# Chunked row loads of 4, 4, 8, 8, 8 tiles, constant products ahead of the first rows, and a straight-line threshold search

**Profile.** How to read it: one execution, slowest core, us unless ns; L and a number is a source line. 1 busy time by engine, 2 the same in 40 slices (tenths; PEclk the granted TensorE clock), 3 DMA queues, 4 the chain that set the end, 5 groups by cost and what they waited for, 6 DMA issues and landing times.

```text
span 767.0 us, 15174 instructions
## 1 busy us (share of the span) xinstructions
PE 567.9 (74%) x3725; PEld 423.0 (55%) x3725; DVE 511.2 (67%) x1910; ACT 402.5 (52%) x1481; POOL 386.0 (50%) x562
## 2 busy tenths in 40 slices
PE   4999999999999989518999289999996101004991
PEld 2677777777777767408999144555554100004781
DVE  3675655576667676657888389999996677203781
ACT  1677777777776766415666246777775100002450
POOL 2354433334565447562555286777776000573774
PEclk9999999999999999958999689999998555555996
DMA  9999993000000000012222400000000000112330
GB/s 329 351 257 248 250 254 75 2 1 1 8 15 9 2 8 20 18 43 59 71 65 58 109 1 1 1 0 0 0 0 1 0 0 0 39 53 61 94 100 18
DMA packets 68800, 50.30 MB, mean 66 GB/s; under 512 B 4696, under 2 KB 65883, under 8 KB 68480
## 3 DMA queue, kind: packets, MB, share of 16 engines
q1 hardware_dynamic: 64192, 41.03, 22.0%
q0 software_dynamic: 4544, 8.54, 3.4%
HBM read 18.45 MB, written 32.01 MB: 66 GB/s over the span
## 4 chain that ended last, share of the span: by engine, by line
PE 39%; DVE 26%; issue 13%; ACT 9%; POOL 6%; DMA 4%; DVEq 2%; SPq 0%; POOLq 0%; ACTq 0%
PE bank L523 6%; DVE num L1366 5%; PE bank L685 5%; PE bank L590 5%; POOL sorted L435 5%; PE bank L693 5%; PE bank L527 4%; PE bank L603 3%; PE bank L555 3%; PE bank L546 3%; ACT pT L852 2%; ACT pr L846 2%; DVE geT L1448 2%; DMA xr<-sorted 2%; ACT pr L844 2%
## 5 line engine op out<-in xcount | busy, mean ns | idle before, releaser
L413 POOL TENSOR_TENSOR pr<-pr,rden 128x256 f32<-128x256 f32 x64 | 39.8, 621 | 146.4 <-DVE rden L1083 144.7
L1074 DVE CUSTOM_DVE_ANT_0 sneg<-bank,cf 128x128 f32<-128x128 f32 (+1 forms) x256 | 76.3, 353 | 48.7 <-PE bank L546 46.4
L435 POOL DMA_INDIRECT sorted<-xt,slots x64 | 63.5, 992 | 80.3 <-DVE slots L1288 62.9
L927 ACT ACTIVATE fnT<-bank 128x128 f32<-128x128 f32 x78 | 22.2, 285 | 130.8 <-PE bank L678 130.8
L844 ACT ACTIVATE pr<-sneg,mneg 128x128 f32<-128x128 f32 x128 | 50.4, 394 | 70.5 <-DVE mneg L1074 70.4
L472 POOL TENSOR_TENSOR arena<-ph,lv 128x1024 f32<-128x1024 f32 x32 | 62.5, 1952 | 28.2 <-DVE ph L1340 28.2
L523 PE MATMUL bank<-nT,wqkv_sb 128*128 128x256 f32 x256 | 71.9, 405 | 0.8 <-ACT nT L879 0.8
L678 PE MATMUL bank<-cf,fn 128*128 128x128 f32 x78 | 24.1, 310 | 64.9 <-DVE fn L1033 63.9
L741 PE MATMUL bank<-arena,cf 128*128 128x512 f32 x128 | 67.7, 612 | 1.8 <-POOL arena L472 1.6
L590 PE MATMUL bank<-pT,vv 128*64 128x256 f32 (+1 forms) x512 | 55.7, 339 | 17.2 <-ACT pT L852 14.1
L685 PE MATMUL bank<-fnT,arena 128*128 128x128 f32 x468 | 68.4, 284 | 0.0
(11 more groups left out here) (217 smaller groups left out, 1428.4 us busy)
## 6 DMA issues: line engine op xcount, KB each, us to landing
sorted<-pad SPq DMA_DIRECT2D x8, 2112.0 KB, 23.4
sorted<-pad SPq DMA_DIRECT2D x2, 2574.0 KB, 25.1
xr<-sorted SPq DMA_DIRECT2D x78, 66.0 KB, 1.9
w_sb<-in_w SPq DMA_DIRECT2D x1, 4624.0 KB, 14.0
xt<-in_x SPq DMA_DIRECT2D x4, 512.0 KB, 8.7
w_sb<-in_w SPq DMA_DIRECT2D x1, 2048.0 KB, 17.8
xt<-x_mid SPq DMA_DIRECT2D x4, 512.0 KB, 5.9
sorted<-xt,slots POOLq DMA_INDIRECT x64, 2.3
```

The lines of the kernel that those rows point to most:

```text
L435: pool.indirect_dma_start(dst, bass.IndirectOffsetOnAxis(ap=slots[:, t:t + 1].bitcast(u32), axis=0), xt[:, t, :], None).then_inc(rs("scatt ...
L1074: ins = dve.tensor_tensor_reduce(sneg[:, h % 4, tb:2 * tb + 1, :].rearrange("p n s -> p (n s)"), Sb[h % 2][:, tb * P:(2 * tb + 1) * P], ma ...
```

**Old kernel.**

- time, median of 3 runs: 774.7 us (772.63 to 774.74)
- time of the profiled execution: 769.39 us
- its span: 767.0 us
- TensorE matmul busy: 567.9 us, 74% of the span
- VectorE busy: 511.2 us, 67%
- ScalarE busy: 402.5 us, 52%
- GpSimd busy: 386.0 us, 50%
- chain that ended last: PE 39%, DVE 26%, issue 13%, ACT 9%, POOL 6%, DMA 4%

**Reference program.**

```python
x = L0_attn_x
x = x + _L0_attn_ref(_layernorm(x), Wqkv, Wo)          # softmax attention, 8 heads of 64, causal, sinusoidal positions
x = x + _L0_ffn_ref(_layernorm(x), W1, b1, W2, b2, Wr, br)   # 8 experts, hidden 512, each token to its best expert
x = x + _L1_attn_ref(_layernorm(x), w_attn, w_proj)    # causal linear attention, 16 heads of 8, elu + 1 features
x = x + _L1_ffn_ref(_layernorm(x), Wg, W1, W2)         # 8 experts, hidden 256
...
def _L1_ffn_ref(x, Wg, W1, W2):                        # the routing that the threshold search serves
    cap = max(1, T // E)                               # 512 tokens for each expert
    probs = jax.nn.softmax(xt @ Wg, axis=-1)
    pT = probs.T
    _, top_idx = jax.lax.top_k(pT, cap)
    sel = jnp.zeros((E, T), dtype=bool).at[jnp.arange(E)[:, None], top_idx].set(True)
    masked = jnp.where(sel, pT, -jnp.inf)
    assigned = sel.any(axis=0)
    tok2exp = jnp.where(assigned, jnp.argmax(masked, axis=0), jnp.argmax(pT, axis=0))
```

**Modification.** The four chunks of 8 tiles become five, of 4, 4, 8, 8 and 8 tiles, in the first load and in the reload, with the statistics of the second to the fifth placed one step each. TensorE multiplies a constant tile 24 times into a bank that is free, before the first rows; it waits for the projection's weights only after the rows were turned. The cast of the constants to bf16 comes after the first normalised rows. The 15 search rounds are written out without a loop, and the candidates of the next round are prepared (16 of them, in `follow`) while TensorE sums the counts, so that choosing the survivor gives the next candidates directly.

```diff
 CAP = NTOK // E
 LN_EPS = 1e-5
 LA_EPS = 1e-6
+CUTS = (0, 4, 8, 16, 24, 32)
+NCH = len(CUTS) - 1
 CH = 8
-NCH = NT // CH
 MAXT = NT + E - 1
 RING = 6
 ROW = D + 4
...
         lgT = sb("lgT", [P, 2 * P])
         geT = sb("geT", [P, 3, 2 * P])
         flagsT = sb("flagsT", [P, 2, 2 * P])
-        thr = sb("thr", [P, 1], i32)
         cand = sb("cand", [P, 4], i32)
         counts = sb("counts", [P, 4], bf16)
-        passed = sb("passed", [P, 4])
+        passed = sb("passed", [P, 4, 4])
+        follow = sb("follow", [P, 4, 4], i32)
         need = sb("need", [P, E])
 
         xr = sb("xr", [P, RING, ROW])
...
         search = sem("search")
         pool_passed, dve_passed, act_passed = sem("pool_passed"), sem("dve_passed"), sem("act_passed")
         yb_ready = sem("yb_ready")
+        warm_ready = sem("warm_ready")
         rows_known = sem("rows_known")
 
         l_red, l_eps, l_rec = sem("l_red"), sem("l_eps"), sem("l_rec")
...
         @block.sync
         def _(sp):
             def load_x(c, src, sems):
-                sp.dma_start(xt[:, CH * c:CH * (c + 1), 0:D], src[:, CH * c:CH * (c + 1), :]).then_inc(sems[c], 16)
+                sp.dma_start(xt[:, CUTS[c]:CUTS[c + 1], 0:D], src[:, CUTS[c]:CUTS[c + 1], :]).then_inc(sems[c], 16)
             load_x(0, x_tiles, loaded_x)
             sp.dma_start(cf[:, :], consts).then_inc(loaded_c, 16)
             sp.dma_start(wqkv_sb[:, :], wqkv).then_inc(loaded_a, 16)
...
         @block.gpsimd
         def _(pool):
 
+            pool.memset(ohb[:, :, :], 1.0).then_inc(warm_ready, 1)
             pool.memset(pad[:, :], 0.0).then_inc(pool_const, 1)
             pool.memset(tile0[:, :, :], 1.0).then_inc(pool_const, 1)
             pool.memset(one8[:, :], 1.0).then_inc(pool_const, 1)
...
 
             def rstd_chunk(n):
 
-                tiles = slice(CH * (n % NCH), CH * (n % NCH + 1))
+                tiles = slice(CUTS[n % NCH], CUTS[n % NCH + 1])
                 pool.wait_ge(stats_done, n + 1)
                 pool.tensor_scalar(ve[:, tiles], mv[:, tiles, 1], LN_EPS, None, ALU.add).then_inc(ve_known, 1)
                 pool.tensor_copy(xt[:, tiles, MEAN], mv[:, tiles, 0])
                 pool.wait_ge(ve_known, n + 1)
-                pool.tensor_tensor(xt[:, tiles, RSTD], ve[:, tiles], halves[:, 0:CH], ALU.pow).then_inc(rstd_known, 1)
+                pool.tensor_tensor(xt[:, tiles, RSTD], ve[:, tiles], halves[:, 0:tiles.stop - tiles.start], ALU.pow).then_inc(rstd_known, 1)
                 if n >= NCH:
 
                     pool.wait_ge(rstd_known, n + 1)
...
                 late = pr[:, h2, 1:3, :].rearrange("p h n s -> p h (n s)")
                 pool.tensor_tensor(late, late, bc(rows[:, 1, :, None], [P, 2, 2 * P]), ALU.mult).then_inc(S["scaled"], 1)
 
-            early = [(1, 0), (1, 2), (2, 0)]
+            early = [(0, 2), (1, 0), (1, 2), (2, 0)]
 
             def attention(b, u, turn):
                 for j in range(NPAIR):
...
 
         @block.tensor
         def _(pe):
-            pe.wait_ge(loaded_c, 16)
-            pe.wait_ge(loaded_a, 16 * 2)
-            pe.wait_ge(pool_const, 15)
-
 
             def g_wait(b, use):
 
...
                 if tb == TB - 1:
                     mm.then_inc(S["proj_full"], 1)
 
+            pe.wait_ge(warm_ready, 1)
+            for _ in range(24):
+                pe.matmul(Sb[0][:, 0:E * NT], ohb[:, 0:4, :].rearrange("p e t -> p (e t)"),
+                          ohb[:, :, :].rearrange("p e t -> p (e t)"), start=True, stop=True)
+            pe.wait_ge(loaded_c, 16)
+            pe.wait_ge(pool_const, 15)
+
             for b in range(2):
                 wait(pe, S["n_ready"], b + 1)
                 for tb in range(TB):
                     mm = pe.transpose(Mb[:, (TB * b + tb) * P:(TB * b + tb + 1) * P], n_tok[:, b, tb, :], ident_f)
             mm.then_inc(S["nt_ps"], 2)
+            pe.wait_ge(loaded_a, 16 * 2)
             for n in range(6):
                 front(0, 0, n)
 
...
             for c in range(2):
                 mm = pe.transpose(bank[5][:, c * P:(c + 1) * P], by_token[:, c * P:(c + 1) * P], ident_f)
             mm.then_inc(rs("p_turned", 1), 1)
-            with pe.Fori(0, ROUNDS // 3) as m:
-                for j in range(3):
-                    wait(pe, rs("ge_ready", 1), 3 * m + j + 1)
-                    pe.matmul(Cb[:, 0:4], same_b, counts[:, :], start=True, stop=True).then_inc(rs("cnt_ps", 1), 1)
+            for n in range(ROUNDS):
+                wait(pe, rs("ge_ready", 1), n + 1)
+                pe.matmul(Cb[:, 0:4], same_b, counts[:, :], start=True, stop=True).then_inc(rs("cnt_ps", 1), 1)
             wait(pe, rs("f_ready", 1), 1)
             for f in range(2):
                 for c in range(2):
...
             def linear_attention(i, k4, turn):
                 u = k4 % 2
                 if within(i, 0, NT):
-                    if isinstance(i, int) and i in (0, CH):
-                        act.wait_ge(shift_known, 1 if i == 0 else NCH)
+                    if isinstance(i, int) and i in CUTS[0:3]:
+                        act.wait_ge(shift_known, (1, 2, NCH)[CUTS.index(i)])
                     wait_apart(act, l["t_ps"], i - 1, act_passed) if not isinstance(i, int) else wait(act, l["t_ps"], i - 1)
                     act.activation(ln[:, u, :], xt[:, bass.ds(i, 1), 0:D].rearrange("p o d -> p (o d)"), ACT.Identity,
                                    bias=shift[:, bass.ds(i, 1)], scale=xt[:, bass.ds(i, 1), RSTD]).then_inc(l["n"], 1)
...
 
             def stats_chunk(n, loaded):
 
-                tiles = range(CH * (n % NCH), CH * (n % NCH + 1))
+                tiles = range(CUTS[n % NCH], CUTS[n % NCH + 1])
                 dve.wait_ge(loaded[n % NCH], 16)
                 for t in tiles:
                     last = dve.bn_stats(stats[:, t, :], xt[:, t, 0:D])
...
             dve.wait_ge(rstd_known, 1)
 
 
-            dve.wait_ge(loaded_c, 16)
-            dve.tensor_copy(cb[:, :], cf[:, :])
             dve.wait_ge(pool_const, 15)
 
             def norm_rows(b, u):
...
 
             norm_rows(0, 0)
             norm_rows(1, 1)
+            dve.wait_ge(loaded_c, 16)
+            dve.tensor_copy(cb[:, :], cf[:, :])
             dve.wait_ge(loaded_a, 16 * 2)
             for use in range(4):
                 add_pos(0, 0, use)
 
-            early = [(0, 3), (1, 1), (1, 3)]
+            early = [(0, 1), (0, 3), (1, 1), (1, 3)]
 
             def attention(b, u, turn):
                 for j in range(NPAIR):
...
                     if j == 1 and within(b, 2, B + 2):
                         route_stats(b - 2, u)
                     if j == 2 and within(b, 0, B - 2):
-                        if isinstance(b, int) and b == 2:
-                            dve.wait_ge(rstd_known, NCH)
+                        if b in (0, 2):
+                            dve.wait_ge(rstd_known, 2 if b == 0 else NCH)
                         norm_rows(b + 2, u)
                     if isinstance(b, int) and (b, j) in early:
                         stats_chunk(early.index((b, j)) + 1, loaded_x)
...
             dve.wait_ge(rs("p_turned", 1), 1)
             link(dve.tensor_copy(lgT[:, :], bank[5][:, 0:2 * P]))
             dve.memset(counts[:, :], float(2 * P))
-            link(dve.memset(thr[:, :], 0))
-
-            def search_round(n, done):
-
-                def step(ins, j):
-                    ins.then_inc(search, 1)
-                    dve.wait_ge(search, done + j)
-                step(dve.tensor_tensor(cand[:, :], bits_sb[:, bass.ds(n, 1), :].rearrange("p o j -> p (o j)"),
-                                       bc(thr[:, 0:1], [P, 4]), ALU.bitwise_or), 1)
+            link(dve.tensor_copy(cand[:, :], bits_sb[:, 0, :]))
+
+
+            def search_round(n):
+
                 for j in range(3):
                     ins = dve.tensor_scalar(geT[:, j, :], lgT[:, :], cand[:, j:j + 1].bitcast(fp32), None, ALU.is_ge,
                                             ALU.add, accum_out=counts[:, j:j + 1])
                 ins.then_inc(rs("ge_ready", 1), 1)
+                if n + 1 < ROUNDS:
+                    link(dve.tensor_tensor(follow[:, :, :], bc(bits_sb[:, n + 1, :, None], [P, 4, 4]),
+                                           bc(cand[:, None, :], [P, 4, 4]), ALU.bitwise_or))
+                else:
+                    link(dve.tensor_copy(follow[:, :, :], bc(cand[:, None, :], [P, 4, 4])))
                 dve.wait_ge(rs("cnt_ps", 1), n + 1)
-                step(dve.scalar_tensor_tensor(out=passed[:, :], in0=Cb[:, 0:4], scalar=float(CAP),
-                                              in1=cand[:, :].bitcast(fp32), op0=ALU.is_ge, op1=ALU.mult), 2)
-                step(dve.tensor_reduce(thr[:, :].bitcast(fp32), passed[:, :], AX.X, ALU.max), 3)
-            with dve.Fori(0, ROUNDS // 3) as m:
-                for j in range(3):
-                    search_round(3 * m + j, 9 * m + 3 * j)
```

(6 more changed lines are left out.)

**Estimate beforehand.** The prediction took three stages, each bound by a dependent chain and not by the sum of the work: start -4.5, reload -0.5, search -5.2 us. Together -10.2 us, from 774.7 to 764.5 us, with a range of 759 to 770.

**After the run.** The edit saved 1.5% of the run time.

The changed kernel takes 761.57 us (median of 4 runs, 759.43 to 763.93) where the kernel before takes 773.66 us (median of 4, 771.88 to 774.74). The ratio is 0.9847, with a 95% interval of 0.9808 to 0.9886: 12.1 us, or between 8.8 and 14.9 us, faster. Forecast were 764.5 us and a range of 759 to 770.

A forecast was written before the change was run, and what follows sets the result against it.

The forecast's parts named there:

- Its stages: Start, reload and search, each bound by a dependent chain: -4.5, -0.5 and -5.2 us, in sum -10.2 us.
- The search, forecast at 5.2 us: Threshold search: the candidate operation and its link leave each round, 15 at about 0.25 us, plus 5 boundaries at about 0.3.
- five loop boundaries: Threshold search: VectorE sits idle for 0.44 us before the candidate operation at a loop boundary; about 0.3 us saved at each.
- The start, forecast at 4.5 us: First load to first projections: about 3 us from shorter chunks and the cast, about 2 from products of constants; together -4.5 us.
- The shorter chunk: Kernel start: four tiles halve the statistics (-0.8), shorten the power by roughly 0.7, load and aggregation by about 0.7 together.
- late weights: First projections: the products of constants save less than about 2 us if the projection's weights land late.
- its two parts, 3 and 2: Kernel start: about 3 us from four tiles and the moved cast, about 2 more from the products of constants.
- the one on the products of constants: First four projections: TensorE starts cold, 2.07 us against 1.03 later; constant products bring the short durations, saving about 2 us.
- That the attention waits for no absolute time: Attention behind the start: it waits for no absolute time, so the start's -4.5 us should reach the end.
- The reload, forecast at 0.5 us: Reload: the shorter chunk gives about 2 us, one more chunk's 2.3 us on busy VectorE takes nearly all back; -0.5 us.
- The forecast way to a slower kernel: Start, both attentions, search: waiting for weights, VectorE stalls of 2 to 3 us each, 0.3 us per round; about 778 us; slower 0.02.

**Why the prediction was right, and in which steps it missed.**

The kernel became faster, by 12.1 us where 10.2 were forecast, and the time lay in the forecast range. The main cause is the shorter threshold search, 4.6 us, together with an earlier start of the attention, 2.8 us. With TensorE's clock held up at the end of the attention in both kernels, the whole change is worth 7.7 us (with idle stretches of TensorE there filled by products of constants, 768.89 us before and 761.22 us after): 4.6 us are the search's stretch, 2.8 us the earlier first scores, and the reload adds nothing. The medians of the spans say the same, 766.7 and 759.35 us, some 7.4 apart. The other 4.4 us of the 12.1 are no stage of the change: part of them is lost clock in the executions of the kernel before, part lies outside the spans. The forecast named neither. Its stages sum to 10.2 us where they gave 7.4, so that it came nearer to the measured 12.1 than to what the change did is luck; with 7.7 us alone the time would have been 766.0 us, still inside the range.

**The search, forecast at 5.2 us, gave 4.6.** The forecast was that the candidate operation leaves the chain of each of the 15 rounds, for 0.25 us, and that five loop boundaries cost some 0.3 us each. Both mechanisms hold: the stretch fell from 36.1 to 31.5 us in every kernel that had the new search, rounds took 2.06 us where they had taken 2.26 inside the loop and 2.57 over its boundary, and the new search alone brought the kernel to 0.9928 (0.9900 to 0.9957) of its time. The sizes were too large. Fifteen rounds in iterations of three have four boundaries between them and not five, and a round gained 0.20 us and not 0.25. The step from the reduction to the next comparison fell from 0.50 to 0.20 us, but part of it came back elsewhere: from the start of TensorE's sum to that of the choice of the survivor it was 0.22 us before,

```profile
615.44 0.19 PE L811 MATMUL bank<-counts,cb 128*128 128x4 bf16 x1 [2.08 <-DVE geT L1448]
615.66 0.16 DVE L1452 SCALAR_TENSOR_TENSOR passed<-bank,cand 128x4 f32<-128x4 f32 x1 [0.28 <-PE bank L811]
```

and 0.30 us after (605.16 to 605.46). The preparing operation, 0.17 us, ends 0.08 us later than the readout of the counts that used to stand last there, and VectorE is idle for 0.27 or 0.28 us behind it in both kernels. It is not the width of the operation that costs: 16 candidates take 0.17 us where 4 took 0.16. So preparing the next candidates under TensorE's sum is nearly free, but not quite.

**The start, forecast at 4.5 us, gave 2.8 with the clock held up.** The shorter chunk did what was said of it: normalised rows 3.1 us earlier (9.44 to 6.30 us). From there the projections began only 2.5 us earlier: the turned rows were ready at 8.63 us, and TensorE waited until 9.57 for the load of the positions, which it does not read and which shares a semaphore with the weights that had landed at about 7.4. A kernel with a semaphore for the weights alone was not run. The forecast had allowed for late weights by taking 4.5 us where its two parts, 3 and 2, add to 5. The step that failed is the one on the products of constants, which were to make the first projections fast and save 2 us. The granted clock of the changed kernel at its start:

```profile
6.00:7.00 1.00, 0.13 (x2) 0.00 (x0) 0.70 (x3) 0.00 (x0) 0.27 (x1) 1.00 0.90 339
...
9.50:11.00 1.50, 1.43 (x3) 1.18 (x4) 0.00 (x0) 0.00 (x0) 0.00 (x0) 0.50 1.17 302
11.00:12.00 1.00, 1.00 (x3) 0.67 (x2) 0.24 (x1) 0.00 (x0) 0.00 (x0) 0.50 1.18 298
...
13.00:14.00 1.00, 1.00 (x6) 0.66 (x5) 0.08 (x1) 0.60 (x1) 0.00 (x0) 1.00 0.97 277
```

The products end at 6.13 us, TensorE then works only 0.86 us until 9.57, and the clock is down at 0.50 when the projections come: four of them take 2.08 us, as with the products left out (2.08). The four turns between, 7.05 to 7.91 us, took 0.86 us here and in two more of the four traced kernels with products, and 1.11 in the fourth and in all four without, so the clock had been up here and was lost again. What the products are worth in the end is not resolved. The eight projections after the first four took 2.04, 2.04, 2.31 and 3.15 us in four traced kernels with products and 2.14, 2.56, 2.92 and 3.15 in four without; from the first projection to the first scores it was 7.2 to 8.6 us with them and 7.6 to 8.6 without. The Trainium skill, "TensorE: Matmul & The Clock Gate", Part 1, says that "the default state is throttled, and activity releases the throttle"; this trace agrees, with 0.50 at 9.57 us, behind an idle stretch of 1.66 us, and 1.00 from 13 us on, when TensorE had been busy since.

**That the attention waits for no absolute time, so that the start's gain reaches its end, failed in the traced execution.** The attention began 3.3 us earlier and its last projection came 0.6 us earlier. At its end TensorE waits 3.15 us for ScalarE in both kernels. In the traced execution of before the clock stayed at 1.00, in that of the changed kernel it fell to 0.50, and eight projections took 2.05 us in place of 1.14; from first scores to last projection that made 304.1 us in place of 301.4. Filling the idle time with products of constants brought 301.4 back, and the last projection was then 2.7 us ahead of that of the filled kernel before. Taken alone, the two profiles make the change look worth 4.9 us.

**Where the 12.1 us come from.** The fill alone took 4.1 us off the median of the kernel before (772.98 to 768.89 us), while the changed kernel has 761.22 us with it and had 761.57 without. Of the 4.1 us, 2.8 are in the span (medians 769.5 and 766.7 us), with a mean granted clock of 0.872 to 0.883 in the ten unfilled executions and of 0.882 to 0.884 in the seven filled. So the median of before carries about 3 us of clock loss, and that of the changed kernel's four executions hardly any, although its traced one does. That the loss of before stands at the attention's end is inferred from where the fill was put: the traced executions of the kernels with the old start kept the clock there. The other 1.3 us lie outside the span, and the same part counts in the 12.1: the device time exceeded the span by 3.5 us in the median of 26 executions of the kernel before and by 1.8 in the four of the changed kernel. What makes that part is not shown, nor why the executions differ. Four executions are few: the changed kernel without the products had a median of 764.7 us, that with only the reload put back into four chunks 765.1, and the intervals of their ratios overlap that of the changed kernel. How much of the 4.4 us would return with more runs stays open; no run tells whether the earlier start changes how often the clock falls.

**The reload, forecast at 0.5 us, gave nothing, for the reason named.** The forecast was a gain of about 2 us, nearly all taken back by the 2.3 us of one more chunk's statistics on a full VectorE; by these two numbers nothing is left, and nothing it was. The first statistics take half as long, and the first row is normalised earlier: 6.2 us after the reload's issue in place of 9.1. The fifth chunk's 2.3 us of statistics then stand between two sums on VectorE, and the lead, counted from the issue, goes from 1.7 us at the first sum to none at the second. With the reload alone put back into four chunks the stage took 173.4 us against 173.5. TensorE's clock takes part: it came back only at about 447.0 us before and 446.1 after, so what ran earlier ran at 0.50. One execution can move this stage more than the chunks do: with the search alone changed it took 174.6 us, the clock coming back at about 449.5.

The forecast way to a slower kernel (projections that wait for their weights, an extra chunk that stalls VectorE by 2 to 3 us in each attention, 0.3 us of a loop boundary in every written-out round) came about only in its first part, for the positions and not the weights, and for 0.9 us. Written-out rounds showed no loop-boundary cost at all (2.06 us each), and the statistics of the fifth chunk held VectorE up in the linear attention alone: the softmax attention lasted the same from first scores to last projection in both kernels once the clock was held up (301.3 us before the change, 301.4 after).

**What to carry to other kernels.**

In a chain of dependent rounds, prepare all the next candidates while the other engine sums, so that the choice of the survivor is the next input; measure the operation in the shadow, as it may stick out by some hundredths of a microsecond each round, here 0.08. Look for the load that arrives last before placing products that raise TensorE's clock, and for a semaphore that makes an engine wait for a load that it doesn't read: here the products ended at 6.13 us, the real work began at 9.57, and what they brought is not resolved. Products that last until then were not run at the start; at the attention's end, where they filled the idle time, the clock stayed up. A gain at the start must be followed to the next idle stretch of TensorE, and two traces must be compared stretch by stretch with their granted clocks before their spans are subtracted: here the spans of two traces said 4.9 us, the medians 12.1, and 7.7 was what the change did with the clock held up.

**What the runs showed of the hardware that I had not expected.**

The same idle stretch of 3.15 us at the attention's end was followed by a granted clock of 1.00 in two traced kernels (those with the old first load) and of 0.50 in four, where it fell between 312.0 and 313.1 us, in two of them before the idle stretch had ended. In the kernel without the products of constants the lower clock lasted only until about 316 us, and the attention took 302.5 us; in the changed one it lasted through the attention, and it took 304.1. That the old first load protects it does not follow: 19 of 26 executions of the kernel before had spans above 769 us, and none of the seven with the idle time filled had one above 767.3. The Trainium skill, "TensorE: Matmul & The Clock Gate", Part 1, says that the moment at which the clock changes is not tied to the kernel's start and so differs from one execution of a kernel to the next. The starts of three traced kernels that share the same code there agree: their eight projections after the first four took 2.14, 2.56 and 2.92 us, so the clock came back at different points of the same work.

Before the first change that a trace records, the granted clock reads 1.00 whatever it was: four projections of the kernel before took 2.07 us at a reading of 1.00, and four took 1.03 us later. Durations, not the reading, tell the clock there.

The power on GpSimd over 8 values in each partition took 1.69 us and over 4 values 1.05 us, so halving it saves 0.64 us and not half of its time.
